# A layer kernel's first two stages as one block, half 0 of the tokens ahead of half 1

## The chip, the cores and the metric

The kernel runs on one core of one Trainium2 chip. The metric is device time in microseconds for one launch, the median of several runs. Before the change it is 1638.38 us (three runs, 1635.93 to 1639.02). The core has five engines that work beside each other, each through its own queue in order, and meet only through semaphores: TensorE (PE; PEld are its weight loads), VectorE (DVE), ScalarE (ACT), GpSimd (POOL) and SyncE (SP), which issues the DMAs.

## The reference

One layer on x of 2 x 512 tokens by 512, all in float32:

```python
xn = layernorm(x)
out = x + mamba2(xn) + ffn(xn)

# mamba2: 128 heads of 64, 8 groups of B and C with 128 states, chunks of 128 tokens
gate, hBC, dt = split(xn @ in_proj_w.T)
hs, B, C = split(silu(conv4(hBC) + conv_b))
dt = softplus(dt + dt_bias); A = -exp(A_log)
A_cs = cumsum over a chunk of A*dt
M = (C . B) * exp(A_cs[l] - A_cs[s])        # within a chunk, lower triangle
y = M @ (hs*dt) + (C @ carried state) * exp(A_cs) + D*hs
out_m = rmsnorm(y * silu(gate)) * norm_weight @ out_proj_w.T

# ffn
z = xn @ W.T + b
m = sum over 8 experts of p * (xn @ A_e) @ B_e      # rank 16 each
ffn = z + min(0.5 * |z| / (|m| + 1e-6), 1) * m
```

## The kernel before

The 1024 tokens are 8 chunks of 128 (TC), 4 per batch entry; a batch entry is called a half. Matmuls in near-float32 precision are made of three (mm3, L58 to L60): each operand is split into a high part (hi, by ScalarE) and a low part (lo, by VectorE or GpSimd), and hi x hi, hi x lo and lo x hi are summed. One projection of 128 rows for one half is 12 matmuls with 512 columns (project, L158).

There are four stages, each written as a block; at the end of a block all engines meet. The order on each engine is written by hand.

**Stage one** (L167 to L474). SyncE loads x and the small weights; GpSimd makes the masks ident, tri and after. VectorE measures mean and variance of all chunks and makes xn (normalize, L341 to L359); half 0 is normalized first, then all of half 1 is measured, then x_lo of half 0 (x_low, L334) and only then xn of half 1. TensorE turns xn (L419), ScalarE copies the turned xn to x_hi (L278), VectorE subtracts to x_lo (L338). TensorE computes dt of half 0, turns half 1, computes dt of half 1, then u, the low-rank product, of both halves (L416 to L434), turns dt back (L438), and makes z and m of the eight chunks (L440 to L450). Beside it VectorE does the softplus of dt as a chain of steps with 1024 elements per partition (L376 to L395), with the bias additions z_out(c) (L365) put between them; GpSimd adds x to each z (L267) as soon as z_done says so. ScalarE copies each m and squares m and z for the norms (L303 to L312). When dt_done comes (L395), TensorE makes the decays (L453) and the cumulative sums cst (L457), then the four fills of group 0 (L461 to L472): f = 0, 1 are C of both halves, f = 2, 3 are B. In between it turns cs (L466). VectorE combines z and m with gamma (L402 to L410) and SyncE stores x_plus_ffn, cs_rows and cs_grow.

**Stage two** (L525 to L683). Eight groups g. TensorE: ones products for whole (L580), then for each g the four fills of group g+1 and products(g), which are 6 transposes of B (L565) and 8 C.B products (L570). Each fill goes through ScalarE's first tap (tap_first, L502), VectorE's three further taps (taps_rest, L510), and ScalarE's silu (L614). VectorE keeps the turned B as b_tok (L648) and the masked products as cb (L652). ScalarE and GpSimd split the weights (split_hi L152, split_lo L156) that SyncE loads into one buffer w_raw (load_pair L142): each load waits for the split before it. GpSimd copies C (L678). A fill of group g waits until the convolution has read the bank of the fill four earlier (L554). At the end stand the first two fills of stage three.

**Stage three** (L686 on) loops over 64 tiles of 128 channels (fills, states, outputs L763 to L828), and stage four makes the output projection. Neither is touched.

Quoted, because the change moves exactly these waits:

```python
for c in range(TC):                       # GpSimd, stage one
    pool.wait_ge(z_done, c + 1)
    pool.tensor_tensor(xt[:, c], z_sb[:, c], xt[:, c], ALU.add).then_inc(zx_done, 1)
```

## Time and profile before

| | us |
|---|---|
| median of three runs | 1638.38 |
| profiled execution, time | 1636.83 |
| profiled execution, span | 1635.1 |
| TensorE busy | 1593.6 |
| VectorE, ScalarE, GpSimd busy | 1226.5, 1187.8, 811.4 |
| granted clock of TensorE, mean | 0.994 |

The span runs from the first to the last instruction; the launch adds 1.7 us. Times in rows are counted from the span's start. A timeline row gives start, duration, engine, line, operation, out<-in, shape and count; brackets hold the idle time ahead and what ended it.
### The profile page before, as it was taken

To read this page: it belongs to the slowest core of one execution; us is meant where nothing else is said; L and a number is where in the kernel's file an instruction comes from. 1 tells how busy PE (TensorE), PEld (TensorE's weight loads), DVE (VectorE), ACT (ScalarE), POOL (GpSimd) and SP (SyncE) were. 2 spreads that over 40 slices of the span, in tenths; PEclk is the share of its full clock that TensorE was granted. 3 is DMA by queue.
4 is the path that set the end of the run, shared out by engine and by line. 5 is a ranking of instruction groups with operands and counts; after the bars stand their busy time and mean duration, and the time that the engine had idled before them with its cause. 6 is when DMAs were issued, how large, how long until landed. Compare 5 with 4: busy or idle time off the path is not lost. (4 is left out here: it accounts for less than half of the span.)

```text
span 1635.1 us, 28547 instructions
## 1 busy us (share of the span) xinstructions
PE 1593.6 (97%) x10404; PEld 1347.1 (82%) x10404; DVE 1226.5 (75%) x2065; ACT 1187.8 (73%) x2323; POOL 811.4 (50%) x487
## 2 busy tenths in 40 slices
PE   5899999999999999999999999999997999999999
PEld 4578888888888888888888888888886888888887
DVE  5878867676767676767767676767677899888896
ACT  3454488888888888888888888888888454444442
POOL 3312267776767676767676767777775000000000
PEclk9999999999999999999999999999999999999999
DMA  3031055455555545464645454545456634443321
GB/s 138 1 109 46 26 188 187 168 177 179 174 182 166 189 159 196 152 204 151 204 149 206 143 207 148 199 157 191 165 182 222 241 142 155 155 139 112 136 103 52
DMA packets 125898, 253.41 MB, mean 155 GB/s; under 512 B 8768, under 2 KB 44736, under 8 KB 123584
## 3 DMA queue, kind: packets, MB, share of 16 engines
q1 hardware_dynamic: 125760, 251.59, 45.0%
q8 instruction: 84, 1.38, 0.3%
q14 instruction: 54, 0.44, 0.1%
HBM read 212.76 MB, written 38.80 MB: 154 GB/s over the span
## 5 line engine op out<-in xcount | busy, mean ns | idle before, releaser
L58 PE MATMUL bank<-x_hi,w_hi 128*128 128x512 f32 x1152 | 461.6, 401 | 1.3 <-DVE bc L510 1.3
L60 PE MATMUL bank<-x_hi,w_lo 128*128 128x512 f32 x1152 | 450.0, 391 | 0.0
L59 PE MATMUL bank<-x_lo,w_hi 128*128 128x512 f32 x1152 | 449.0, 390 | 0.0
L510 DVE SCALAR_TENSOR_TENSOR hs<-bank,par,hs 128x511 f32<-128x511 f32 (+2 forms) x384 | 287.2, 748 | 178.2 <-ACT hs L502 169.1
L838 ACT ACTIVATE em<-rows,cs_tok 128x128 f32<-128x128 f32 x1024 | 311.9, 388 | 3.2 <-DMA rows<-cs_rows 3.2
L988 POOL TENSOR_TENSOR cg<-grow,c_ch 128x768 f32<-128x768 f32 x128 | 295.3, 2326 | 4.0 <-DMA grow<-cs_grow 4.0
L156 POOL TENSOR_TENSOR w_lo<-w_raw,w_hi 128x1024 fp32r<-128x1024 f32 x73 | 222.7, 3050 | 143.8 <-ACT w_hi L152 143.8
L60 PEld LDWEIGHTS bank<-x_hi,w_lo 128*128 128x128 f32 x1152 | 216.7, 188 | 46.4
L58 PEld LDWEIGHTS bank<-x_hi,w_hi 128*128 128x128 f32 x1152 | 217.1, 188 | 42.2 <-issue 2.1
L59 PEld LDWEIGHTS bank<-x_lo,w_hi 128*128 128x128 f32 x1152 | 217.2, 189 | 40.3
L979 POOL TENSOR_TENSOR xw<-xd,to_end 128x384 f32<-128x384 f32 x128 | 103.9, 832 | 258.0 <-DVE xd L906 258.0
L915 DVE TENSOR_TENSOR em<-em,cb 128x1024 f32<-128x1024 f32 x128 | 186.5, 1457 | 3.1 <-ACT em L844 3.1
L804 PE MATMUL bank<-em,xd 128*64 128x128 f32 x2048 | 180.5, 276 | 1.8 <-DVE prev L929 1.0
L502 ACT ACTIVATE hs<-bank,par 128x512 f32<-128x512 f32 x128 | 98.7, 771 | 113.6 <-PE bank L60 113.6
L938 DVE SCALAR_TENSOR_TENSOR yg<-hs,par,bank 128x512 f32<-128x512 f32 x128 | 95.5, 747 | 112.0 <-PE bank L808 87.6
L996 POOL TENSOR_TENSOR yg<-yg,gate 128x512 f32<-128x512 f32 x128 | 164.0, 1303 | 3.1 <-DVE yg L938 3.1
L808 PE MATMUL bank<-cg,prev 128*64 128x128 f32 x1536 | 149.2, 273 | 0.0
L1104 ACT ACTIVATE rms<-rms 128x1 f32<-128x1 f32 x64 | 13.0, 203 | 180.0 <-DVE rms L1137 180.0
L804 PEld LDWEIGHTS bank<-em,xd 128*64 128x64 f32 x2048 | 121.5, 137 | 24.7 <-issue 23.6
L844 ACT ACTIVATE em<-em 128x1024 f32<-128x1024 f32 x128 | 134.9, 1054 | 0.0
L929 DVE SCALAR_TENSOR_TENSOR prev<-prev,whole,bank 128x64 f32<-128x64 f32 x512 | 115.4, 278 | 20.2 <-ACT prev L850 15.6
L1177 DVE TENSOR_REDUCE g_red<-g_sq 128x128 f32<-128x1024 f32 x64 | 126.6, 1978 | 0.0
(160 smaller groups left out, 2726.2 us busy)
## 6 DMA issues: line engine op xcount, KB each, us to landing
rows<-cs_rows SPq DMA_DIRECT2D x128, 512.0 KB, 5.0
grow<-cs_grow SPq DMA_DIRECT2D x128, 384.0 KB, 6.8
w_raw<-w_pairs SPq DMA_DIRECT2D x73, 512.0 KB, 4.9
gated<-yg SPq DMA_DIRECT2D x128, 256.0 KB, 6.1
g_raw<-gated SPq DMA_DIRECT2D x15, 2048.0 KB, 8.2
cb<-w_out SPq DMA_DIRECT2D x16, 1024.0 KB, 7.3
xt<-x SPq DMA_DIRECT2D x4, 512.0 KB, 5.4
x_plus_ffn<-cb SPq DMA_DIRECT2D x8, 256.0 KB, 2.1
```

The costliest lines, as they stand in the source:

```text
L58: pe.matmul(out, a_hi, b_hi, start=first, stop=False)
L59: pe.matmul(out, a_hi, b_lo, start=False, stop=False)
L60: return pe.matmul(out, a_lo, b_hi, start=False, stop=last)
L156: pool.tensor_tensor(w_lo[:, slot], w_raw[:], w_hi[:, slot].bitcast(F32), ALU.subtract).then_inc(ring["lo"], 1)
L510: dve.scalar_tensor_tensor(dst[:, back:], bank[:, 0:SEQ - back], now[:, TAPS - 1 - back:TAPS - back], dst[:, back:], ALU.mult, ALU.add).th ...
L804: last = pe.matmul(y_bank[b][bass.ts(h, HD), c], xd[:, b, c, bass.ts(h, HD)], em[:, b, h, c], start=True, stop=c == 0)
L808: last = pe.matmul(y_bank[b][bass.ts(h, HD), c], prev[:, b, c - 1, bass.ts(h, HD)], cg[:, b, h, c - 1], start=False, stop=True)
L838: act.activation(em[:, b, h, c], rows[:, b, h, bass.ts(c, CH)], ACT.Relu, scale=-1.0, bias=cs_at(t, b, c, h)).then_inc(s[DROPS[b]], 1)
L844: act.activation(em[:, b], em[:, b], ACT.Exp, scale=-1.0).then_inc(s["exp_done"], 1)
L915: dve.tensor_tensor(em[:, b].rearrange("p h c l -> p h (c l)"), em[:, b].rearrange("p h c l -> p h (c l)"), cb[:, b, q:q + 1].rearrange("p ...
L988: pool.tensor_tensor(cg[:, b].rearrange("p h c l -> p h (c l)"), grow[:, b], c_ch[:, t % G, b:b + 1].rearrange("p b c l -> p b (c l)").to_ ...
L996: pool.tensor_tensor(yg[:, b], yg[:, b], gate[:, t % 2, b], ALU.mult).then_inc(s["gated"], 1)
```

## The change

Stages one and two become one block, so the meeting of the engines between them is gone. What else is different, by engine:

- TensorE: 28 matmuls of ident with tri into bank 7 after the masks are ready, ahead of the first transposes (their result is not used). The order is then: turn half 0, dt and u of half 0, turn half 1, dt and u of half 1; dt waits for each x_lo by itself. After the z loop come the four fills of group 0, and then, between the fills of groups 0 and 1 and among those of group 1: decays, whole, cumulative sums and the turned cs.
- VectorE: chunks 4 and 5 are measured ahead of x_lo of half 0, chunks 6 and 7 behind it. gamma is computed between the first two convolutions. The copies of the turned B, the copy of cs and the last step of x_plus_ffn leave VectorE.
- ScalarE: takes these copies (keep_b, cs_rows) and the scaling of m by gamma (scale_m, in groups 1 to 4). The weight split of fa comes ahead of fw. The splits of the first two weight pairs move into the z loop.
- GpSimd: fw_lo waits for all of xn. The additions of x to z (plus_x) wait for dt_done, the additions of m (plus_m) are new here; both are spread over groups 0 to 3.
- SyncE: other order of loads, and the stores of x_plus_ffn between the weight loads of stage two.
- Memory: xt lies in the part of cb that the last four groups use, z and m have tiles of their own; cb of group 4 waits for ffn_ready.

Added lines, cut to the core (the removed ones are those of the kernel before; functions that are not shown, like z_out, taps_rest or the softplus steps, are the same):

```diff
+WARM = 28
...
+            xt = [cb[:, c // NC, NC + c % NC].rearrange("p c l -> p (c l)") for c in range(TC)]
...
+                xv = x.rearrange("(c p) d -> p c d", p=P)
+                for i in range(4):
+                    sp.dma_start(cb[:, i // 2, NC + 2 * (i % 2):NC + 2 * (i % 2) + 2].rearrange("p g c l -> p g (c l)"),
+                                 xv[:, 2 * i:2 * i + 2]).then_inc(x_loaded[i], 16)
+                sp.dma_start(wd[:], w_dt).then_inc(wd_loaded, 16)
+                sp.dma_start(fa[:], f_a).then_inc(fa_loaded, 16)
+                sp.dma_start(dtb, dt_bias).then_inc(columns_loaded, 16)
+                sp.dma_start(fp, f_p).then_inc(columns_loaded, 16)
+                sp.dma_start(fw[:], f_w).then_inc(fw_loaded, 16)
+                sp.dma_start(alg[:], a_log.partition_broadcast(P)).then_inc(rest_loaded, 16)
+                sp.dma_start(fb[:], f_bm).then_inc(rest_loaded, 16)
+                sp.dma_start(bias[:], f_b.partition_broadcast(P)).then_inc(rest_loaded, 16)
+                load_pair(sp, 0)
+                sp.dma_start(par[:], params).then_inc(rest_loaded, 16)
+                load_pair(sp, 1)
+                load_pair(sp, 2)
+                sp.wait_ge(rest_loaded, 64)
+                sp.wait_ge(cs_kept, 1)
+                sp.dma_start(cs_dram, cs_rows).then_inc(cs_stored, 16)
+                sp.wait_ge(grow_done, 1)
+                sp.dma_start(grow_dram, grow_rows).then_inc(grow_stored, 16)
+                for g in range(1, G):
+                    load_pair(sp, g + 2)
+                    for c in range(2 * (g - 1), min(2 * g, TC)):
+                        sp.wait_ge(ffn_ready, c + 1)
+                        sp.dma_start(ffn_dram[c * CH:(c + 1) * CH], m_sb[:, c]).then_inc(ffn_stored, 16)
+                sp.wait_ge(ffn_stored, 16 * TC)
+                sp.wait_ge(cs_stored, 16)
+                sp.wait_ge(grow_stored, 16)
...
+                for raw, hi, lo, k in ((wd, wd_hi, wd_lo, 1), (fa, fa_hi, fa_lo, 2), (fw, fw_hi, fw_lo, 3)):
+                    pool.wait_ge(hi1, k)
+                    if k == 3:
+                        pool.wait_ge(xn_ready, TC)
+                    pool.tensor_tensor(lo[:], raw[:], hi[:].bitcast(F32), ALU.subtract).then_inc(lo1, 1)
+                for w in range(2):
+                    split_lo(pool, w, w)
+                pool.wait_ge(dt_done, 1)
+
+                def plus_x(c):
+
+                    pool.wait_ge(z_done, c + 1)
+                    pool.wait_ge(zsq, c + 1)
+                    pool.tensor_tensor(xt[c], z_sb[c], xt[c], ALU.add).then_inc(zx_done, 1)
+
+                def plus_m(c):
+
+                    pool.wait_ge(m_scaled, c + 1)
+                    pool.wait_ge(zx_done, c + 1)
+                    pool.tensor_tensor(m_sb[:, c], m_sb[:, c], xt[c], ALU.add).then_inc(ffn_ready, 1)
+
+                for g in range(G):
+                    if g == 0:
+                        for c in range(4):
+                            plus_x(c)
+                    split_lo(pool, g + 2, g % 2)
+                    pool.wait_ge(act_done, g * 4 + 2)
+                    pool.tensor_copy(c_ch[:, bass.ds(g, 1)].rearrange("p g b c l -> p (g b) (c l)"),
+                                     bc[:, g % 2, 0].rearrange("p (b t) -> p b t", b=BATCH)[:, :, CH:]).then_inc(c_kept, 1)
+                    if g < 4:
+                        for c in range(4 + 2 * g, min(6 + 2 * g, TC)):
+                            plus_x(c)
+                        for c in range(2 * g, 2 * g + 2):
+                            plus_m(c)
+
...
+                ln_roots(0)
+                act.wait_ge(wd_loaded, 16)
+                act.activation(wd_hi[:], wd[:], ACT.Copy).then_inc(hi1, 1)
+                act.wait_ge(fa_loaded, 16)
+                act.activation(fa_hi[:], fa[:], ACT.Copy).then_inc(hi1, 1)
+                x_high(range(4))
+                ln_roots(1)
+                act.wait_ge(columns_loaded, 32)
+                dt_bias_added(0)
+                u_scaled(0)
+                x_high(range(4, 8))
+                act.wait_ge(fw_loaded, 16)
+                act.activation(fw_hi[:], fw[:], ACT.Copy).then_inc(hi1, 1)
+                dt_bias_added(1)
+                u_scaled(1)
+                act.wait_ge(rest_loaded, 64)
+                act.activation(alg[:], alg[:], ACT.Exp).then_inc(a_done, 1)
+                act.wait_ge(dve1, 1)
+                act.activation(mag, dtr[:], ACT.Abs).then_inc(mag_done, 1)
+                act.wait_ge(mag_done, 1)
+                act.activation(mag, mag, ACT.Exp, scale=-1.0).then_inc(mag_done, 1)
+                for c in range(TC):
+                    if c == 1:
+                        split_hi(act, 0, 0)
+                    if c == 4:
+                        split_hi(act, 1, 1)
+                    act.wait_ge(m_full, c + 1)
+                    act.activation(m_sb[:, c], bank[:, 6 + c % 2], ACT.Copy).then_inc(m_done, 1)
+                    act.wait_ge(m_done, c + 1)
+                    if c:
+                        act.wait_ge(zsq, c)
+                    act.activation(junk[:, 0], m_sb[:, c], ACT.Square, accum_out=norms[:, 1, c:c + 1]).then_inc(msq, 1)
+                    act.wait_ge(z_done, c + 1)
+                    act.wait_ge(msq, c + 1)
+                    act.activation(junk[:, 0], z_sb[c], ACT.Square, accum_out=norms[:, 0, c:c + 1]).then_inc(zsq, 1)
...
+                def scale_m(g):
+                    act.wait_ge(gam_ready, 1)
+                    for c in range(2 * g - 2, 2 * g):
+                        act.activation(m_sb[:, c], m_sb[:, c], ACT.Copy, scale=gam[:, 0, c:c + 1]).then_inc(m_scaled, 1)
+
+                def keep_b(g):
+                        act.wait_ge(turned, g * 2 + b + 1)
+                        act.activation(b_tok[:, b, :, bass.ds(g, 1), :].rearrange("p c g n -> p c (g n)"),
+                                       turn_bank[:, b, 0:(NC - 1) * CH].rearrange("p (c n) -> p c n", n=NS),
+                                       ACT.Copy).then_inc(turned_read, 1)
+
+                tap_bc(0, 0)
+                act.activation(warm[:], ident[:, 0:1], ACT.Exp)
+                for f in range(1, 4):
+                    tap_bc(0, f)
+                act.wait_ge(dec_full, 1)
+                for b in range(BATCH):
+                    act.activation(to_end[:, b], bank[:, 6 + b, 0:(NC - 1) * HEADS].rearrange("p (c h) -> p c h", h=HEADS), ACT.Exp).then_inc(decays, 1)
+                act.wait_ge(whole_full, 1)
+                for b in range(BATCH):
+                    act.activation(whole[:, b], turn_bank[:, b, HEADS:(NC - 1) * HEADS].rearrange("p (c h) -> p c h", h=HEADS), ACT.Exp).then_inc(decays2, 1)
+                tap_bc(1, 0)
+                csT = bank[:, 4:6].rearrange("p b t -> p (b t)")
+                act.wait_ge(cst_full, 1)
+                act.activation(cs_rows, csT, ACT.Copy).then_inc(cs_kept, 1)
+                act.activation(grow_rows, csT, ACT.Exp).then_inc(grow_done, 1)
+                split_hi(act, 2, 0)
+                tap_bc(1, 1)
+                silu(0, 0)
+                silu(0, 1)
+                act.wait_ge(cs_turned, 1)
+                act.activation(cs_tok[:], bank[:, 6:8].rearrange("p b (c h) -> p (b c) h", h=HEADS), ACT.Copy).then_inc(cs_ready, 1)
+                tap_bc(1, 2)
+                silu(0, 2)
+                silu(0, 3)
+                tap_bc(1, 3)
+                silu(1, 0)
+                silu(1, 1)
+                act.wait_ge(cs_stored, 16)
+                act.wait_ge(grow_stored, 16)
+                keep_b(0)
+                silu(1, 2)
+                scale_m(1)
+                silu(1, 3)
+                for g in range(2, G):
+                    tap_bc(g, 0)
+                    split_hi(act, g + 1, (g + 1) % 2)
+                    for f in range(1, 4):
+                        tap_bc(g, f)
+                        silu(g, f - 1)
+                    keep_b(g - 1)
+                    if g <= TC // 2:
+                        scale_m(g)
+                    silu(g, 3)
+                act.wait_ge(filled2, G * 4)
+                split_hi(act, G + 1, (G + 1) % 2)
+
+                for b in range(BATCH):
+                    act.wait_ge(s["filled"], at("filled", b))
+                    tap_first(act, hs[:, 0, b], hs_bank[:, b], par_of(0), s["tap0"])
+                keep_b(G - 1)
+                for b in range(BATCH):
+                    silu_hs(act, 0, 0, b)
+
...
+                for c in range(4):
+                    stats_of(c)
+                variance(0)
+                normalize(0)
+                for c in range(4, 6):
+                    stats_of(c)
+                x_low(0)
+                for c in range(6, 8):
+                    stats_of(c)
+                variance(1)
+                normalize(1)
+                x_low(1)
...
+                def keep(g):
+
+                    dve.wait_ge(cb_full, g + 1)
+                    if g == 4:
+                        dve.wait_ge(ffn_ready, TC)
+                    dve.tensor_tensor(cb[:, :, bass.ds(g, 1)].rearrange("p b g c l -> p b (g c) l"),
+                                      cb_bank[:].rearrange("p b (c l) -> p b c l", l=CH),
+                                      tri[:].rearrange("p (b c l) -> p b c l", b=1, c=1).to_broadcast([P, BATCH, NC, CH]),
...
+                conv_bc(0, 0)
+                dve.wait_ge(roots, 1)
+                link(dve.tensor_scalar(gam[:, 0], norm_r[:, 1], FFN_EPS, None, ALU.add))
+                link(dve.reciprocal(gam[:, 1], gam[:, 0]))
+                link(dve.scalar_tensor_tensor(gam[:, 0], norm_r[:, 0], CLAMP, gam[:, 1], ALU.mult, ALU.mult))
+                dve.tensor_scalar(gam[:, 0], gam[:, 0], 1.0, None, ALU.min).then_inc(gam_ready, 1)
+                for f in range(1, 4):
+                    conv_bc(0, f)
+                for g in range(1, G):
+                    for f in range(4):
+                        conv_bc(g, f)
+                    keep(g - 1)
+                for b in range(BATCH):
+                    conv(dve, 0, 0, b)
+                keep(G - 1)
+
...
+                def dt_fill(b):
+                    pe.wait_ge(lo1, 1)
+                    for k in range(KT):
+                        pe.wait_ge(xl_done, KT * b + k + 1)
+                        last = mm3(pe, bank[:, b], wd_hi[:, k], wd_lo[:, k], x_hi[:, k, bass.ts(b, SEQ)],
+                                   x_lo[:, k, bass.ts(b, SEQ)], k == 0, k == KT - 1)
...
+                pe.wait_ge(masks, 7)
+                for _ in range(WARM):
+                    pe.matmul(bank[:, 7, 0:P], ident[:], tri[:], start=True, stop=True)
+                turn_x(0)
+                dt_fill(0)
+                u_fill(0)
+                turn_x(1)
+                dt_fill(1)
+                u_fill(1)
+                pe.wait_ge(dtb_added, 2)
+                for c in range(TC):
+                    last = pe.transpose(bank[:, c // NC, bass.ts(c % NC, HEADS)], dt_by_head[:, bass.ts(c, CH)], ident[:])
+                last.then_inc(dt_turned, 1)
+                pe.wait_ge(lo1, 3)
+                pe.wait_ge(rest_loaded, 64)
+                for c in range(TC):
+                    tok = bass.ts(c, CH)
...
+                pe.wait_ge(dve1, 1)
+                pe.wait_ge(u_ready, 2)
+                for f in range(4):
+                    fill_bc(0, f)
+                pe.wait_ge(dt_done, 1)
+                pe.wait_ge(m_done, TC)
+                pe.wait_ge(z_done, TC)
+                for c in range(TC):
+                    last = pe.matmul(bank[:, 6 + c // NC, bass.ts(c % NC, HEADS)], after_diag[:], dtr[:, c], start=True, stop=True)
+                last.then_inc(dec_full, 1)
+                for b in range(BATCH):
+                    last = pe.matmul(turn_bank[:, b], ones[:], dtr[:, NC * b:NC * (b + 1)], start=True, stop=True)
+                last.then_inc(whole_full, 1)
+                fill_bc(1, 0)
+                pe.wait_ge(decays2, BATCH)
+                for c in range(TC):
+                    last = pe.matmul(bank[:, 4 + c // NC, bass.ts(c % NC, CH)], dtr[:, c], tri[:], start=True, stop=True)
+                last.then_inc(cst_full, 1)
+                fill_bc(1, 1)
+                pe.wait_ge(cs_kept, 1)
+                pe.wait_ge(decays, BATCH)
+                for c in range(TC):
+                    last = pe.transpose(bank[:, 6 + c // NC, bass.ts(c % NC, HEADS)], cs_rows[:, bass.ts(c, CH)], ident[:])
+                last.then_inc(cs_turned, 1)
+                for f in range(2, 4):
+                    fill_bc(1, f)
+                products(0)
+                for g in range(2, G):
+                        fill_bc(g, f)
+                    products(g - 1)
+                pe.wait_ge(ring["lo"], G + 1)
+                for b in range(BATCH):
+                    pe.wait_ge(taps, ((G - 1) * 4 + b + 1) * (TAPS - 1))
+                    project(pe, hs_bank[:, b], G % 2, 0, b).then_inc(s["filled"], 1)
+                products(G - 1)
```

## Rows read from the trace of the kernel before

**Rows 1.** The profile page, busy time of the engines (share of the span)

```profile
PE 1593.6 (97%) x10404; PEld 1347.1 (82%) x10404; DVE 1226.5 (75%) x2065; ACT 1187.8 (73%) x2323; POOL 811.4 (50%) x487
```

**Rows 2.** By stretch: from:to, length, busy us (instructions) per engine, clock, DMA share, GB/s

```profile
41.06:73.08 32.02, 30.61 (x112) 20.33 (x110) 29.25 (x21) 16.36 (x37) 11.79 (x6) 1.00 0.00 1
73.08:77.85 4.77, 0.00 (x1) 0.01 (x1) 4.70 (x5) 1.93 (x5) 2.18 (x1) 1.00 0.00 0
...
112.10:200.10 88.00, 88.00 (x468) 75.36 (x466) 74.98 (x103) 42.28 (x61) 22.24 (x14) 1.00 0.12 40
...
210.00:1635.00 1425.00, 1412.56 (x9551) 1200.35 (x9549) 1069.01 (x1856) 1091.03 (x2164) 755.38 (x445) 1.00 0.49 167
```

**Rows 3.** Timeline of TensorE, first 41 us: start, duration, instruction, idle time ahead

```profile
11.68 3.65 PE L419 MATMUL bank<-ident,xn 128*128 128x128 f32 x16 [11.68 <-DVE xn L358]
17.92 0.76 PE L58 MATMUL bank<-x_hi,wd_hi 128*128 128x512 f32 x1 [2.60 <-DVE x_lo L338]
18.48 0.63 PE L59 MATMUL bank<-x_lo,wd_hi 128*128 128x512 f32 x1
18.91 0.63 PE L60 MATMUL bank<-x_hi,wd_lo 128*128 128x512 f32 x1
...
25.64 2.44 PE L419 MATMUL bank<-ident,xn 128*128 128x128 f32 x16 [2.26 <-DVE xn L358]
29.60 0.77 PE L58 MATMUL bank<-x_hi,wd_hi 128*128 128x512 f32 x1 [1.52 <-DVE x_lo L338]
```

**Rows 4.** By stretch, short ones, for the granted clock (last but two columns)

```profile
26.00:27.00 1.00, 1.00 (x11) 1.00 (x10) 0.03 (x1) 0.66 (x2) 0.00 (x0) 1.00 0.00 0
27.00:28.00 1.00, 1.00 (x6) 0.68 (x4) 1.00 (x2) 0.91 (x2) 0.00 (x0) 0.50 0.00 0
34.00:35.00 1.00, 1.00 (x6) 0.82 (x5) 0.00 (x0) 0.40 (x1) 0.00 (x0) 1.00 0.83 332
205.00:207.50 2.50, 2.50 (x7) 2.00 (x6) 1.32 (x3) 0.00 (x0) 1.62 (x2) 0.50 0.96 284
```

**Rows 5.** Timeline of VectorE, first 42 us

```profile
9.62 1.91 DVE L358 TENSOR_SCALAR xn<-xt,mv,ln 128x512 f32<-128x512 f32 x4
11.45 0.68 DVE L346 BATCH_NORM_STATS2 stats<-xt 128x6 f32<-128x512 f32 x1
...
15.30 2.48 DVE L338 TENSOR_TENSOR x_lo<-bank,x_hi 128x512 fp32r<-128x512 f32 x4
...
18.49 7.10 DVE L358 TENSOR_SCALAR xn<-xt,mv,ln 128x512 f32<-128x512 f32 x4
...
41.06 1.23 DVE L372 COPY dtr<-bank 128x1024 f32<-128x1024 f32 x1 [11.61 <-PE bank L438]
```

**Rows 6.** Timeline of GpSimd, fw_lo

```profile
18.80 4.65 POOL L261 TENSOR_TENSOR fw_lo<-fw,fw_hi 128x2048 fp32r<-128x2048 f32 x1 [5.44 <-ACT fw_hi L287]
```

**Rows 7.** Groups of VectorE instructions from 41 to 79 us

```profile
L388 DVE SCALAR_TENSOR_TENSOR xn<-xn 128x1024 f32<-128x1024 f32 x7 | 12.5, 1779 | 0.1
...
L391 DVE SCALAR_TENSOR_TENSOR xn<-xn 128x1024 f32<-128x1024 f32 x1 | 1.2, 1215 | 0.0
```

**Rows 8.** Timeline of TensorE from 77 to 100 us

```profile
77.85 3.49 PE L453 MATMUL bank<-dtr,after 128*128 128x128 f32 x16 [4.77 <-DVE dtr L395]
81.13 2.18 PE L457 MATMUL bank<-tri,dtr 128*128 128x128 f32 x16
...
98.72 0.47 PE L58 MATMUL bank<-x_hi,w_hi 128*128 128x512 f32 x1 [1.30 <-DVE bc L510]
99.03 0.39 PE L59 MATMUL bank<-x_lo,w_hi 128*128 128x512 f32 x1
99.26 0.39 PE L60 MATMUL bank<-x_hi,w_lo 128*128 128x512 f32 x1
```

**Rows 9.** Timeline of VectorE at the end of stage two

```profile
200.94 1.01 DVE L648 TENSOR_SCALAR b_tok<-bank 128x384 f32<-128x384 f32 x2
```

**Rows 10.** Timeline of TensorE at the start of stage three

```profile
203.41 1.06 PE L784 MATMUL bank<-ident,hs 128*128 128x128 f32 x8 [3.11 <-PEq L683]
```

622 lines of the change are left out of this document (213 added, 409 removed).

## The prediction

> **What bounds the kernel now.** I read the busy times first: TensorE is busy 97% of the span [rows 1]. The view by stretch then says where the other 3% lies. After 210 us TensorE is busy 1412.6 of 1425 us [rows 2]; nothing there is touched, so whatever the front of the kernel gains or loses moves the end one for one. The six repeats of stage two from 112.1 to 200.1 us have no idle time of TensorE at all [rows 2]; they keep their matmuls. What is left to gain is before 112.1 us and at the seams: TensorE's timeline of the first 41 us (late start, waits, doubled spacing of matmuls), the hole from 73.1 to 77.9 us, and the end of stage two. So the forecast is a schedule of TensorE from 0 to about 92 us, and each station of it is set against the same one of before. "Group n" is one of the eight pairs of B and C that stage two makes.
>
> **Start and the 28 mask matmuls.** The masks are ready near 2.5 us, and TensorE begins real work at 11.68 us, when the first half of xn is there [rows 3]; that time is set by loads and VectorE, which the change leaves alone up to there. The 28 new matmuls (fp32, 128x128) lie in this idle stretch. Their price: eight of the same kind, the decays (two instructions each), took 3.49 us, mostly at half clock, and the next eight 2.18 us after it had risen [rows 8]; so 0.44 us each at the low clock and 0.24 at the high one. All low: 28 x 0.44 = 12.3 us, from 2.5 to 14.8 us, which would push the first transposes back by 3.2 us. All but nothing of it high: 6.7 us, done at 9.2. What the clock did before: the dt matmuls from 17.92 us on are 0.43 us apart (18.48, 18.91) [rows 3], which is the low level (the granted clock's column says 1.00 there, it seems to have no record yet), at 26 us it is high, at 27 low, at 34 high again [rows 4]. So it rose 5 to 8 us after the dense work from 17.92, and some 4 us after that from 29.60. With a rise after 4, 6 or 8 us, 9, 14 or 18 of the 28 are slow, and they end at 2.5 + 4 + 19 x 0.24 = 11.1, 11.9 or 12.9 us. I take no delay (the ends: 0 and 3.2).
>
> The Trainium skill ("TensorE: Matmul & The Clock Gate", Part 1, What's actually happening) says that low is the default and activity releases the clock, and that the moment of the change varies from run to run. By that rule the sum stays as it is with some tenths of scatter; the two rises above agree, one later than the other.
>
> **Half 0 ahead of half 1.** Before, VectorE measured all of half 1 before the four x_lo of half 0 (15.30 us) [rows 5], TensorE idled 2.60 us, and the dt product of half 0 ran at half clock from 17.92. Now only chunks 4 and 5 (1.9 us) stand ahead of x_lo. Transposes at the high clock: about 1.8 us instead of 3.65 [rows 3], 11.7 to 13.5; VectorE is then at 13.3, four x_lo of 0.62 us [rows 5] to 15.8, and dt of half 0, which now waits for each x_lo alone, ends at 17.1. The low-rank product u of half 0 (12 matmuls of 0.23 us [rows 8], 2.8 us) follows at once, to 19.9: it was done after half 1 and now fills TensorE's wait.
>
> VectorE: chunks 6 and 7 to 17.7, small steps to 18.9, then the four xn of half 1. These took 7.10 us before, against 1.91 for half 0 [rows 5]; beside them GpSimd ran fw_lo for 4.65 us [rows 6] and fa_lo. The change has GpSimd wait with fw_lo until all xn are done, and moves the ScalarE step ahead of it. So xn is complete at 18.9 + 1.9 = 20.8 instead of 25.6: 4.8 us, the largest single piece of the start. Bounds: 1.91 and 7.10. I take 1.91, since nothing is queued on GpSimd there.
>
> The Trainium skill ("SBUF — State Buffer", Two separate sides) says that VectorE and GpSimd share one port pair as an exclusive lock, the later one blocking fully. By a lock the gain is all of 5.2 us, by mere sharing of bandwidth it would be perhaps half; the row, four instructions stretched by about one GpSimd instruction, agrees with the lock.
>
> Half 1: transposes 20.8 to 22.7, x_lo behind them to 24.5, dt to 25.4, u to 28.2, the eight transposes of dt to 29.1, VectorE's copy of dt starts at 29.2 instead of 41.06 [rows 5]. Of these 11.9 us, 4.8 are xn, 5 the two dt products at the high clock (24 matmuls x 0.2), and the rest is u moved into a wait. The cost side: fw_hi now comes after x_hi of half 1 on ScalarE, to 25.4, and fw_lo takes 4.7 us to 30.1; TensorE waits 1 us for it before the z loop. That is the new late one here.
>
> **The z loop** (eight z and eight m products, softplus chain beside it). It is 32.0 us long now, 41.06 to 73.08 [rows 2], 4.1 per chunk, because VectorE puts the z additions between the steps of the softplus, and GpSimd's eight x additions block VectorE: the seven L388 have a mean of 1779 ns, where L391, the same form, takes 1215 unblocked [rows 7]. The change moves these additions past the end of the softplus (GpSimd waits for dt_done), and puts only two weight splits of 2.4 us there. TensorE alone needs 3.67 us per chunk. VectorE's chain without blocking ends near 61, and z_out of each chunk falls 0 to 0.4 us behind what TensorE wants. So the loop runs from 30.2 to about 60.4 us, 30.2 long; if the splits block as much as the additions did it stays 32.0, to 62.2. I take 60.4, against 73.1: 12.7 us earlier, of which 1.8 are this uncertain. ScalarE gets two weight splits in this loop (1.05 us each), inside 2 us of idle per chunk; free.
>
> **The seam between the stages.** Before, TensorE waited 73.1 to 77.85 us for the end of the softplus [rows 2] and its clock fell, so that the decays took 3.49 us instead of 1.94 [rows 8]. Now group 0's four fills (10.9 us) stand there, 60.4 to 71.3, and dt_done at 61 to 62 is long past. All of the 4.8 us of waiting goes, and 1.6 of clock. The block border goes (0.4 us), and so does the wait of 1.30 us before group 1's first fill at 98.72 [rows 8], since group 1's fills now have group 0's convolutions far behind them. What is hidden: ScalarE's last squares, root and table (to 65.5) delay the first tap by 2.5 us, but TensorE first needs that tap's buffer back at 75. Moved pieces on TensorE's queue: decays to 73.2, whole to 75.1, fill 1.0 to 77.9, cumulative sums to 79.8 (decays2 is done near 76.5), fill 1.1 to 82.6, transposes of cs (cs_kept near 81) to 83.4, fills 1.2 and 1.3 to 88.9. ScalarE has the dense list here: cs copy, exponential, split, tap, one table load, two silus, cs_tok, tap, two silus; summed from 79.9 it ends at 89.2, so products(0) starts 0.5 us late. Range of that wait: 0 to 3. Products(0) ends and fill 2.0 starts at 91.8 instead of 112.05. Counted from 77.85: 34.2 us before; now 31.4 from 60.4. Seam in all: 4.8 + 2.8 = 7.6.
>
> **Groups 2 to 7** stay at their 13.3 us. ScalarE takes over the two B copies (0.9 us) and, in four groups, two m scalings (1.2): from a group's last fill to the next group's first, 5.1 us, it has 4.4 us of work, so no tap is late. GpSimd gets additions of x and m, 4 x 1.3 in four groups. Queued behind them is split_lo for the group after next: it ends some 10.6 us after the last fill and is wanted 15.6 us after. SyncE's weight loads are queued behind ffn_ready in the same way, with more room. VectorE loses work. Cost nothing, with 5 us of cover per group. The x and m stores move from the border into these groups, where DMA is nearly idle.
>
> **End of stage two.** The border waits for VectorE: two B copies at 200.94 (1.01 us) [rows 9], then cb, end near 203.1, TensorE starts at 203.41 [rows 10]. The copies leave VectorE; ScalarE's last silu ends at about the same time as cb. Gain 1.0 us (0 to 1.3).
>
> **Sum.** 12.7 + 7.6 + 1.0 = 21.3 us. The profiled execution of before took 1636.83 us (span 1635.1), so 1615.5; the median of the three runs is 1638.38, 1.5 above it, so 1617.1 for the median.
>
> **Rivals.** (a) The clock stays or falls low in the start: the mask matmuls end before it rises, or the waits up to 1 us between 13.5 and 30 us let it fall. For it: it fell at 27 us, after a wait of 2.3 us ahead of the transposes at 25.64 [rows 3, 4]. Against: the new waits are at most 1 us. Price: the mask tail 3.2, plus dt and u of half 0 at 0.43 instead of 0.23, some 2.5 to 5: 6 to 8 us in all, 1623 to 1625. (b) The shorter wait at the second border (2.3 instead of 3.3 us) keeps the clock up through stage three's first matmuls, which ran at half clock for some 3.4 us [rows 4]: up to 1.7 more, 1615.4; but VectorE's em is ready only when TensorE gets there, so mostly nothing. (c) The dense ScalarE list around groups 0 and 1 costs more than summed (each wait 0.2 us more, or cs stores late ahead of keep_b): 2 to 5 us at products(0) and (1), 1619 to 1622. (d) Slower: the moved m and x work turns GpSimd into the bound of the four groups: split_lo waits behind m additions, these behind ScalarE's scaling, and SyncE's next load behind both. It decides only when that chain grows by more than 5 us per group; every us beyond costs 4 us in all, and to lose all 21 it must grow by over 10 us. At 11 us: 1617.1 + 4 x 6 = 1641. Against: GpSimd's longest blocked addition was 2.2 us, four of them add 3.7 only. (e) The new order does nothing because TensorE catches up anyway: excluded by 12.4 us of idle in 1425 later [rows 2].
>
> **Chances.** Forecast as summed, 1615 to 1619.5: 0.60. (a) 0.13, (b) 0.09, (c) 0.14, (d) 0.02, others 0.02. The range runs from 1612.5 (all bounds low: 1.7 of clock, z loop at TensorE's own pace, no wait at products(0)) to 1624.5 (most of (a) and (c)). A difference under 0.2%, 3.3 us, can't be told from no change: faster 0.96, same 0.02, slower 0.02.
>
> **What would show it.** Mask matmuls 0.44 apart, then 0.24, ending by 12 us; xn of half 1 in about 2 us; the dt copy at 29; the z loop's end at 60 to 62; no idle of TensorE from there but under 1 us before products(0); fill 2.0 at 92; stage three's first transpose near 182. A dt copy after 32, or matmuls 0.43 apart after 12 us, is (a); idle ahead of a tap or of products is (c); TensorE waiting for w_lo is (d).

## The result, and the profile after

The changed kernel takes 1616.07 us (median of four runs, 1615.95 to 1616.13) against 1638.34 us before beside it: a ratio of 0.9867, 95% interval 0.985 to 0.9884, 1.3% faster. The forecast was 1617.1 us. The profiled execution of after took 1616.02 us against 1636.83, so 20.8 us less where the sum said 21.3; the medians differ by 22.3 us here, and by 23.3 and 21.6 in two later series. The agreement is partly luck: the start missed by 2.4 us, and two later terms gave most of that back.

The page of after, span and busy times:

```profile
span 1614.2 us, 28676 instructions
...
PE 1593.4 (99%) x10460; PEld 1350.7 (84%) x10460; DVE 1206.4 (75%) x2040; ACT 1199.6 (74%) x2348; POOL 818.2 (51%) x495
```

Busy time of TensorE is the same 1593 us as in [rows 1], and idle time went from 42 to 21 us. But the mask matmuls are 8.2 us of that busy time. Without them the real work is 8.4 us shorter than before, mostly since more of it ran at the high clock, and TensorE's wait for real work is 12.5 us shorter. By stretch (columns as in [rows 2]):

```profile
62.90:93.50 30.60, 30.60 (x164) 25.68 (x163) 19.96 (x31) 21.28 (x34) 10.77 (x8) 1.00 0.14 52
93.50:181.00 87.50, 87.50 (x464) 74.83 (x464) 65.82 (x85) 51.48 (x83) 34.98 (x24) 1.00 0.19 61
...
190.00:1614.20 1424.20, 1412.68 (x9553) 1200.64 (x9551) 1069.74 (x1856) 1092.15 (x2167) 756.67 (x445) 1.00 0.49 168
```

From the end of the z loop at 62.9 us to the border TensorE has no idle time. From fill 2.0 to the end of the last product it is 88.3 us, 93.23 to 181.5, as before (112.05 to 200.3).

The timeline of TensorE at the start, against [rows 3]:

```profile
2.50 8.24 PE L642 MATMUL bank<-tri,ident 128*128 128x128 f32 x56 [2.50 <-POOL after_diag L328]
13.53 3.35 PE L621 MATMUL bank<-ident,xn 128*128 128x128 f32 x16 [2.78 <-DVE xn L535]
...
23.32 1.97 PE L621 MATMUL bank<-ident,xn 128*128 128x128 f32 x16 [0.84 <-DVE xn L535]
...
32.60 0.50 PE L59 MATMUL bank<-fw_hi,x_hi 128*128 128x512 f32 x1 [0.41 <-POOL fw_lo L334]
```

The mask matmuls ran from 2.50 to 10.74 us, but then TensorE waited 2.78 us for VectorE: the first transposes begin at 13.53, not at 11.68. In the short stretches the granted clock tells the rest:

```profile
12.00:13.00 1.00, 0.00 (x0) 0.00 (x0) 1.00 (x2) 0.00 (x0) 1.00 (x1) 0.99 0.79 304
14.00:16.00 2.00, 2.00 (x12) 2.00 (x11) 1.75 (x5) 1.06 (x2) 0.00 (x0) 0.50 1.01 407
17.00:18.00 1.00, 1.00 (x6) 0.82 (x5) 0.98 (x2) 0.51 (x1) 0.00 (x0) 1.00 0.00 0
```

It fell during that wait and came back after 16 us, so the first transposes took 3.35 us (1.97 for the second set at 23.32). Why xn was late stands in the timelines of VectorE and GpSimd, against [rows 5, 6]:

```profile
9.65 3.83 DVE L535 TENSOR_SCALAR xn<-cb,tiny 128x512 f32<-128x512 f32 x4
...
21.35 1.91 DVE L535 TENSOR_SCALAR xn<-cb,tiny 128x512 f32<-128x512 f32 x4
...
32.22 1.22 DVE L558 COPY dtr<-bank 128x1024 f32<-128x1024 f32 x1 [5.09 <-PE bank L651]
...
63.52 1.23 DVE L581 SCALAR_TENSOR_TENSOR dtr<-dt,alg 128x1024 f32<-128x1024 f32 x1
```

```profile
10.53 1.27 POOL L334 TENSOR_TENSOR wd_lo<-wd,wd_hi 128x512 fp32r<-128x512 f32 x1 [8.08 <-ACT wd_hi L386]
11.75 1.45 POOL L334 TENSOR_TENSOR fa_lo<-fa,fa_hi 128x512 fp32r<-128x512 f32 x1
27.96 4.58 POOL L334 TENSOR_TENSOR fw_lo<-fw,fw_hi 128x2048 fp32r<-128x2048 f32 x1 [14.77 <-ACT fw_hi L396]
```

xn of half 0 took 3.83 us instead of 1.91; wd_lo and fa_lo of GpSimd lie on top of it, from 10.53 to 13.2. xn of half 1 took 1.91 us instead of 7.10, as forecast, and fw_lo follows later. The z loop then runs from 32.60 to 63.0. The softplus steps inside it, against [rows 7]:

```profile
L574 DVE SCALAR_TENSOR_TENSOR xn<-xn 128x1024 f32<-128x1024 f32 x7 | 10.0, 1433 | 0.1
...
L577 DVE SCALAR_TENSOR_TENSOR xn<-xn 128x1024 f32<-128x1024 f32 x1 | 1.2, 1215 | 0.0
```

1433 ns instead of 1779. Then the moved pieces, against [rows 8]:

```profile
73.73 1.95 PE L701 MATMUL bank<-dtr,after_diag 128*128 128x128 f32 x16
...
80.00 1.95 PE L709 MATMUL bank<-tri,dtr 128*128 128x128 f32 x16
...
93.23 0.47 PE L59 MATMUL bank<-x_hi,w_hi 128*128 128x512 f32 x1
```

The decays take 1.95 us instead of 3.49, and the first fill of group 2 starts at 93.23 instead of 112.05. Last the second border, VectorE and TensorE, against [rows 9, 10]:

```profile
182.13 1.21 DVE L594 TENSOR_TENSOR cb<-bank,tri 128x1024 f32<-128x1024 f32 x1
```

```profile
183.68 1.94 PE L831 MATMUL bank<-ident,hs 128*128 128x128 f32 x8 [2.18 <-PEq L730]
...
198.54 0.66 PE L851 MATMUL bank<-em,xd 128*64 128x128 f32 x8
```

All stations in one table (us in the trace; "forecast" from the prediction's text, the last two derived from its sum):

| station | before | forecast | after | off by |
|---|---|---|---|---|
| first transposes | 11.68 | 11.7 | 13.53 | +1.8 |
| copy of dt | 41.06 | 29.2 | 32.22 | +3.0 |
| z loop begins | 40.78 | 30.2 | 32.60 | +2.4 |
| z loop ends | 73.08 | 60.4 | 62.98 | +2.6 |
| fill 2.0 | 112.05 | 91.8 | 93.23 | +1.4 |
| stage three begins | 203.41 | 182.2 | 183.68 | +1.5 |
| end of span | 1635.1 | 1613.8 | 1614.2 | +0.4 |

### The profile page after: what moved, and what is told of

Read it like the earlier page. It is cut to its first block and busy times, and to the rows that moved or that the text cites. A ratio compares the mean times of both kernels' runs of the same rounds, so it can differ in the third digit from the quotient of the medians.

```text
span 1614.2 us, 28676 instructions
## 1 busy us (share of the span) xinstructions
PE 1593.4 (99%) x10460; PEld 1350.7 (84%) x10460; DVE 1206.4 (75%) x2040; ACT 1199.6 (74%) x2348; POOL 818.2 (51%) x495
## 5 line engine op out<-in xcount | busy, mean ns | idle before, releaser
L976 DVE SCALAR_TENSOR_TENSOR prev<-prev,whole,bank 128x64 f32<-128x64 f32 x512 | 115.3, 277 | 17.4 <-ACT prev L897 12.5
```

## The experiments

Whole times of the changed kernel scatter by up to 3.6 us, so each run is read first at two places in its trace that scatter less: the copy of dt, and the first transposes of stage three. For the changed kernel three profiles give 32.22, 31.70 and 32.35 us for the copy and 183.68, 183.16 and 183.80 us for the transposes; "183.5" below is the middle of the latter. A single profile can't tell less than about 0.4 us there. The stretch between the two places is far steadier: it is 151.43 to 151.47 us in all nine profiles whose code is that of the changed kernel from the copy of dt on (before: 162.35). So the scatter at stage three's start comes from ahead of the copy, and the price of an edit behind the copy is read best from this stretch.

**The changed kernel again** (twice, same code).

> The changed kernel once more, as the measure for the runs beside it. The theory that its front is now the same in every execution expects 1616.1 us within 0.3, though the kernel before scattered over 3 us. A rival, that the 1.2 us which stages three and four gave beside the forecast were chance, expects some runs near 1617.

> The changed kernel again, for the comparison with the next one on the same chip. Two things scatter in it so far: whether the clock falls at the start of stage three (no fall: the first output matmul 13.3 us after the first transpose, with a fall 14.9), and the loads there. Expected 1614.5 to 1616.1 us.

1614.48 us (1612.52 to 1616.10; ratio 0.986, 0.9843 to 0.9877) and 1615.17 us (1613.52 to 1615.97; 0.9866, 0.9851 to 0.9881). The first median lies below what both the theory and its rival expected, so the narrow 1615.95 to 1616.13 of the first series was chance. One source of the scatter shows in the traces, the granted clock at 185 us, first in after and then in same_again, with TensorE's timeline of the latter:

```profile
185.00:186.00 1.00, 1.00 (x5) 0.90 (x4) 0.54 (x2) 0.13 (x1) 0.00 (x0) 0.50 0.78 186
```

```profile
185.00:186.00 1.00, 1.00 (x6) 0.83 (x5) 1.00 (x3) 0.00 (x0) 0.32 (x1) 1.00 0.88 270
```

```profile
183.16 1.07 PE L831 MATMUL bank<-ident,hs 128*128 128x128 f32 x8 [2.19 <-PEq L730]
...
196.44 0.66 PE L851 MATMUL bank<-em,xd 128*64 128x128 f32 x8
```

The wait at the border is the same (2.18 and 2.19 us), yet in one execution the clock falls and in the other not, and the first output matmul comes 14.86 or 13.28 us after the first transpose. Eight of fourteen profiles (before included) show 14.8 to 15.0 us, the others 13.2 to 14.0; two of these, before_fw_late and b_copies_dve, kept the clock even after 3.10 and 3.11 us. Of the 1.6 us only part reaches the end: from that matmul to the end of the span the executions without a fall take 1416.2 to 1420.1 us, those with one 1415.5 to 1416.8.

**GpSimd's first two subtractions held back.**

```diff
-                    if k == 3:
-                        pool.wait_ge(xn_ready, TC)
+                    pool.wait_ge(xn_ready, TC if k == 3 else NC)
```

> GpSimd also holds wd_lo and fa_lo back until the four xn of half 0 are written. Theory (these two, now ahead in time, blocked VectorE: xn took 3.83 us where it took 1.91 before, and this is the larger part of the 3.0 us by which the copy of dt came later than forecast): xn takes 1.9 us, the first transposes start at 11.6 instead of 13.5 us, the wait after the mask matmuls shrinks to 0.9 us, so the clock stays high too; copy of dt at 29 to 29.5, in all 2.5 to 3.3 us less: 1612.8 to 1613.6. Rival (the loads of x, still running, slowed xn, not GpSimd): xn stays at 3.8 us and the time at 1616.1.

> GpSimd's wd_lo and fa_lo held back behind xn of half 0, once more. In the trace its stage three began 1.9 to 2.4 us earlier than in the changed kernel, but the medians differed by only 0.7 us. Theory (the difference at stage three's start reaches the end, the rest was chance of the clock there): 1.5 to 2.5 us less than the changed kernel beside it, 1612.3 to 1614 us. Rival (stage three or four takes it back): 0.7 us or less.

1613.77 us (1613.44 to 1615.13; ratio 0.9858, 0.9843 to 0.9873), and in the second series 1613.50 us (1612.92 to 1613.64; 0.9856, 0.9842 to 0.9871) beside 1615.17 for the changed kernel. TensorE, VectorE and GpSimd of hold_5:

```profile
2.50 7.89 PE L641 MATMUL bank<-tri,ident 128*128 128x128 f32 x56 [2.50 <-POOL after_diag L328]
11.61 1.97 PE L620 MATMUL bank<-ident,xn 128*128 128x128 f32 x16 [1.22 <-DVE xn L534]
```

```profile
9.64 1.91 DVE L534 TENSOR_SCALAR xn<-cb,tiny 128x512 f32<-128x512 f32 x4
...
29.75 1.23 DVE L557 COPY dtr<-bank 128x1024 f32<-128x1024 f32 x1 [5.10 <-PE bank L650]
```

```profile
11.71 1.28 POOL L333 TENSOR_TENSOR wd_lo<-wd,wd_hi 128x512 fp32r<-128x512 f32 x1 [9.26 <-DVE xn L534]
```

With nothing on GpSimd, xn takes 1.91 us, transposes begin at 11.61 and run at the high clock (1.97 us), and dt is copied at 29.75 (29.82 in the first profile): the 29.2 of the forecast within 0.6. How much of the gain is the lock and how much the clock, two other runs with the changed kernel's front tell. The first transposes of old_seam:

```profile
13.46 1.97 PE L621 MATMUL bank<-ident,xn 128*128 128x128 f32 x16 [2.98 <-DVE xn L535]
```

Here, and in b_copies_dve after a wait of 1.64 us, the clock stayed up although xn was late, and dt was copied at 31.61 and 31.75 us. So GpSimd's two subtractions cost 1.9 us at the copy, and the low clock of the first transposes, where it came, up to 0.7 more.

Stage three begins at 181.20 and 181.27, 2.3 us earlier. The loads are issued alike in both versions, so they are not the cause. At the end 0.7 us were gained in one series and 1.7 in the other, between the two theories, since the scatter is as large. The intervals of the ratios overlap, so that this version beats the changed kernel is shown in the trace, not in the whole times.

**The mask matmuls**: none, 40, and none in the version above.

```diff
-WARM = 28
+WARM = 0
```

> No matmuls on masks. Theory A (they bring the clock up early and the first work profits, though the clock fell again at 13 us during the wait of 2.8 us): the first transposes stay at 13.5 us, the low clock lasts from there until 5 to 8 us later instead of until 16.4, so dt and part of u of half 0 run 0.43 apart; of these VectorE's work up to 23.3 us hides all but 1 to 2 us: 1617 to 1618.5 us. Theory B (they gained nothing, as the clock had fallen anyway): 1616.1.

> 40 matmuls on masks instead of 28, which fills TensorE until 10.7 + 12 x 0.24 = 13.6 us, where xn of half 0 comes. Theory (the clock fell at 13 us because of the wait of 2.8 us): it now stays high, the first 16 transposes take 1.8 instead of 3.35 us, and with ScalarE's and VectorE's steps behind them dt of half 0 is 1.5 us earlier; xn of half 1 waits for VectorE's x_lo of half 0, so up to 1.5 us reaches the end: 1614.6 to 1615.5. Rival (the first transposes are paced by something else, or VectorE hides them): 1616.1.

> As the kernel ahead, without matmuls on masks. Their removal alone moved stage three's start by only 0.2 to 0.7 us, while VectorE was late with xn and x_lo. Theory (their worth is hidden behind VectorE's late xn): now, with xn at 11.6 us, transposes and dt of half 0 run at the low clock, 3.65 + 5.1 instead of 1.8 + 3.0 us, u may end after xn of half 1, and stage three starts 1.5 to 3 us later than in the kernel ahead (182.8 to 184.3 in the trace). Rival (VectorE's chain from x_lo to xn of half 1 hides the low clock in any case): under 0.8 us.

TensorE of masks_40 and of hold_no_masks:

```profile
2.50 11.75 PE L642 MATMUL bank<-tri,ident 128*128 128x128 f32 x80 [2.50 <-POOL after_diag L328]
14.08 1.91 PE L621 MATMUL bank<-ident,xn 128*128 128x128 f32 x16
```

```profile
11.36 3.65 PE L620 MATMUL bank<-ident,xn 128*128 128x128 f32 x16 [11.36 <-DVE xn L534]
```

Without masks: 1616.91 us (ratio 0.9875, 0.986 to 0.989), stage three at 183.85 against 183.5. The whole time is 2.4 us over that of same_again, but 0.8 over that of the first series; the rest of the 2.4 lies in the scatter. With 40: 1617.54 us (0.988, 0.9866 to 0.9895). The transposes begin 0.5 us late behind the masks but take 1.91 us, and stage three begins at 183.29, 0.2 us earlier and no earlier than in same_again. The gain in time that the first theory expected isn't there; the longer time came behind that station, where TensorE waited 2.3 us for em early in stage three. Without masks and without the lock: 1614.81 us (0.985 to 0.988), stage three at 181.71 against 181.2. So 28 masks are worth 0.3 to 0.5 us at that station in both versions, about the least that single profiles can tell. The copy of dt bounds it: 32.40 without masks, 31.61 to 32.35 in the six profiles with 28, depending on whether the clock fell in the wait. Without the lock it is 20.98 us from the start of xn of half 0 to the copy without masks and 20.11 with them, so 0.9 us; xn itself happened to start 0.3 us earlier in the run without.

My expectation of 1.5 to 3 us in the last run was wrong; its rival (under 0.8) is right at the station and about right with that early start taken off. I had priced the dt product of half 0 at the low clock too. But only the transposes ran low (3.65 us): the matmuls of dt behind them were already 0.23 us apart, so the transposes brought the clock up as the masks would have. VectorE then hides what is left: TensorE is ready for xn of half 1 0.83 us early with masks and 0.69 us early without.

**One wait in the kernel before.**

```diff
                         pool.wait_ge(hi1, k)
+                        if k == 2:
+                            pool.wait_ge(xn_ready, TC)
```

> The kernel before with one wait more: GpSimd holds fw_lo back until all xn are written. Theory of the lock: the four xn of half 1 take 1.9 instead of 7.10 us, so TensorE turns half 1 at 20.4 instead of 25.64 us, but dt of half 0 at the low clock now ends at 23.4, so it starts at 23.4; dt and u follow 2.2 us earlier, and z begins 2 to 3 us earlier unless fa_lo (ready near 26.5) is late: 1635 to 1636.5 us against 1637.7. Rival (xn was slow for its own reasons, such as loads): xn stays at 7.1 us and the time too.

1632.28 us (nine runs, 1630.15 to 1633.09) against 1636.78: ratio 0.9971, 0.9961 to 0.998. VectorE and TensorE:

```profile
18.55 1.92 DVE L360 TENSOR_SCALAR xn<-xt,mv,ln 128x512 f32<-128x512 f32 x4
...
35.87 1.22 DVE L374 COPY dtr<-bank 128x1024 f32<-128x1024 f32 x1 [9.69 <-PE bank L440]
```

```profile
198.82 1.07 PE L786 MATMUL bank<-ident,hs 128*128 128x128 f32 x8 [3.10 <-PEq L685]
```

xn of half 1 takes 1.92 us (7.10 in [rows 5]), dt is copied at 35.87 instead of 41.06, and stage three begins 4.6 us earlier. That one wait is worth 4.5 us of the change's 22, in whole times too. It brought more than the 2 to 3 us expected, since the clock took another course in this execution. The matmuls of dt of half 0 started 0.23 us apart and fell to 0.43 at 19.3 us; the transposes of half 1 began at 22.04 instead of 25.64, and dt of half 1 behind them ran at the high clock, which it did not before. So the 4.5 us are the lock and what the clock gave back with it; the trace of one execution doesn't split them. xn of half 1 was there at 20.5, so VectorE was no longer what TensorE waited for.

**The x additions back in the z loop.**

```diff
+                for w in range(2):
+                    split_lo(pool, w, w)
+                    for c in range(4 * w, 4 * w + 4):
+                        plus_x(c)
                 pool.wait_ge(dt_done, 1)
```

with the later calls of plus_x and the old two splits taken out.

> The changed kernel with GpSimd's eight additions of x back in the z loop. Theory of the lock: VectorE's steps of 1.2 us become 2.2 where an addition runs, the chain from the copy of dt to dt_done grows from 32.5 to 35 or 37 us, and the z loop from 30.3 to 31.5 to 32.2 us; group 0's fills hide the later dt_done, so 1 to 2 us reach stage three's start (184.5 to 185.7) and the end: 1616 to 1618. Rival (TensorE paces the loop): loop stays 30.3 us, no change of the end.

1619.34 us (1618.35 to 1619.47; ratio 0.9894, 0.9879 to 0.9909). VectorE's softplus steps and TensorE's last m:

```profile
L571 DVE SCALAR_TENSOR_TENSOR xn<-xn 128x1024 f32<-128x1024 f32 x7 | 14.0, 2000 | 0.1
```

```profile
64.70 1.02 PE L662 MATMUL bank<-fb,ut 128*128 128x512 f32 x2
```

Each of the seven steps takes 2000 ns, the chain from the copy of dt (31.68) to dt_done 38.8 us instead of 32.5, and the z loop is 33.7 us long and ends at 65.7 instead of 62.5 in same_again, where dt was copied at 31.70. Stage three begins at 186.43; from the copy of dt to there it is 154.75 us instead of 151.46, so 3.3 us later. The lock theory holds, at more than its size (3.3 us for the 1 to 2 expected, a chain of 38.8 for 35 to 37): both the additions and the weight splits block, and TensorE's banks wait for z_out behind them (1.63 us before the last chunk).

**Group 0's fills behind the decays again.**

```diff
-                for f in range(4):
-                    fill_bc(0, f)
                 pe.wait_ge(dt_done, 1)
...
                 last.then_inc(whole_full, 1)
+                for f in range(4):
+                    fill_bc(0, f)
                 fill_bc(1, 0)
```

> The changed kernel with group 0's four fills behind the decays and whole, as before, instead of ahead of them. Theory (the softplus chain, now 32 us from the copy of dt, ends 1.9 us after TensorE's last z and m): TensorE waits about 1.9 us for dt_done, so only 1.9 of the 4.8 us that the hole once had come back; the clock stays high, so stage three starts 1.9 to 2.5 us later (185.1 to 186.2 in the trace instead of 183.2 to 183.7) and the time is 1616.5 to 1618.5 us. Rival (the whole hole is hidden by the order alone, as the forecast booked it): 4 to 5 us more, 1619 to 1621.

1618.99 us (1617.98 to 1623.84; ratio 0.9903, 0.9886 to 0.992). TensorE:

```profile
64.88 2.02 PE L699 MATMUL bank<-dtr,after_diag 128*128 128x128 f32 x16 [2.52 <-DVE z_upper L554]
```

TensorE waits 2.52 us, where it waited 4.77 before, and from the copy of dt (31.61) to stage three's start at 185.79 it is 154.18 us, 2.7 more. The clock stays up (the decays take 2.02 us). Not all of this is the old hole. The wait ends with VectorE's last bias addition, which comes behind dt_done (64.14):

```profile
62.91 1.23 DVE L581 SCALAR_TENSOR_TENSOR dtr<-dt,alg 128x1024 f32<-128x1024 f32 x1
64.05 0.68 DVE L554 TENSOR_TENSOR z_upper<-bank,bias 128x512 f32<-128x512 f32 x1
```

The changed kernel waits for all of z ahead of the decays; the kernel before waited there for dt_done alone. Less these 0.6 us, the wait for dt_done is the 1.9 expected. So the order of the fills is worth 2.1 us, or 2.7 with the wait for z, and the rest of the 4.8 had already gone with the shorter softplus chain. The median lies between the theory's and the rival's range and decides nothing.

**The copies of B on VectorE again.** ScalarE's keep_b is taken out, and VectorE's keep gets

```diff
+                    for b in range(BATCH):
+                        dve.wait_ge(turned, g * 2 + b + 1)
+                        dve.tensor_scalar(b_tok[:, b, :, bass.ds(g, 1), :].rearrange("p c g n -> p c (g n)"),
+                                          turn_bank[:, b, 0:(NC - 1) * CH].rearrange("p (c n) -> p c n", n=NS),
+                                          1.0, None, ALU.mult).then_inc(turned_read, 1)
```

> The changed kernel with the copies of the turned B on VectorE again. Theory: groups 0 to 7 keep their 13.3 us, only the border grows, stage three's first transposes start 3.1 us after the last matmul instead of 2.2: 0.9 us more in the trace; the whole time moves by 0.9 plus up to 1.7 by the clock, which falls after the longer wait in every run, 1615.5 to 1618. Rival (ScalarE's extra work cost something in the groups): stage three starts at the same time or earlier.

1617.90 us (1616.64 to 1619.16; ratio 0.9887, 0.9872 to 0.9901). TensorE:

```profile
184.13 1.07 PE L827 MATMUL bank<-ident,hs 128*128 128x128 f32 x8 [3.11 <-PEq L726]
```

The wait at the border is 3.11 us instead of 2.19, 0.9 us as expected, and nothing else moved: the cumulative sums began at 79.51 us (79.49 in same_again). The extra work of ScalarE costs nothing in the groups. The clock did not fall after this longer wait, against the expectation's "in every run".

**The old order of the halves.**

```diff
                 dt_fill(0)
-                u_fill(0)
                 turn_x(1)
                 dt_fill(1)
+                u_fill(0)
                 u_fill(1)
```

with x_low(0) of VectorE behind all measurements and u_scaled(0) of ScalarE behind dt_bias_added(1).

> The changed kernel with the order of the halves as before: VectorE measures chunks 4 to 7 ahead of x_lo of half 0, and u of half 0 stands behind dt of half 1 again. Theory (u filled a wait of TensorE, and fw_lo, ready at 32.5 us, caps what this can bring): the copy of dt comes 2 to 2.8 us later (34 to 34.8), the z loop starts 1 to 1.5 us later (33.6 to 34), and stage three starts 1 to 1.6 us later (184.5 to 185.2); 1615.8 to 1617.5 us. Rival (the order of the halves brought the whole 2.8 us of u): 2.8 us later at each.

1617.03 us (1616.16 to 1618.63; ratio 0.9877, 0.986 to 0.9893). TensorE:

```profile
33.92 1.04 PE L649 MATMUL bank<-ident,dt 128*128 128x128 f32 x8
...
37.59 1.02 PE L663 MATMUL bank<-fb,ut 128*128 128x512 f32 x2
```

The transposes of dt come 2.7 us later (33.92 against 31.2), the first m 2.0 us later (37.59 against 35.6), and stage three begins at 186.46, 2.9 us later. The rival was right: u's whole 2.8 us come back. From the copy of dt (34.99) to there it is 151.47 us, as in the changed kernel, so all of the cost lies ahead of the copy; against the two profiles of the changed kernel in which the clock fell ahead of 14 us, as it did here, it is 2.7 to 2.8 us. The loop begins only 2 us later, but its pace is set by z_out between the softplus steps, and these start from the copy of dt.

## Why the prediction came out as it did

- **Start, wrong.** The step that failed: that the time of the first transposes "is set by loads and VectorE, which the change leaves alone up to there". The change leaves VectorE alone but not GpSimd. Before, wd_hi waited for three loads and wd_lo began at 12.08 us, after xn; now it waits for one, and wd_lo and fa_lo begin at 10.53, inside xn. The copy of dt missed by 3.0 us: 1.9 are these two subtractions, 0.6 the clock that fell in the longer wait, and 0.5 were there in the hold run too (29.75 for the 29.2 forecast). The z loop began 2.4 us late. The price of the lock was known from xn of half 1; I didn't ask which GpSimd work had moved under xn of half 0.
- **Lock and clock.** Four xn took 7.10 us beside fw_lo and 1.91 without it, 1.91 and 3.83 without and with wd_lo and fa_lo, and a softplus step 1215 ns alone and 2000 on average beside the additions. The Trainium skill ("SBUF — State Buffer", Two separate sides) has VectorE and GpSimd share a port pair as an exclusive lock; the trace agrees in both directions. With equal waits at the border the clock fell in one execution and not in the next. The Trainium skill ("TensorE: Matmul & The Clock Gate", Part 1, What's actually happening) has the moment of a change vary from run to run; the trace agrees.
- **Rise of the clock.** Nearly right: the masks ended at 10.74 us, 0.4 before the forecast's 11.1 to 12.9. That the clock then stays up was not: against rival (a) stood that the new waits are at most 1 us, and the first was 2.78, since xn was late. By the prediction's own signs (a dt copy after 32 us) rival (a) came in part: the clock was low from about 13 to 16.4 us. It cost some 0.6 us and not the 6 to 8 priced, because only the transposes ran low. The long low stretch that its price stood for came in no run and stays untested.
- **xn of half 1 and the halves.** Right: 1.91 us, and u's 2.8 us fill a wait, shown by halves_old.
- **The z loop.** Right: 30.4 us long against 30.2. The other end, 32.0, was for splits that block as much as the additions had; they did so less (1433 ns on average against 1779). With both in the loop it is 33.7.
- **The seam.** In sum 1.1 us better than forecast: fill 2.0 comes 30.3 us after the loop's end, not 31.4. The wait of 0.5 us before products(0) didn't come, the other 0.6 are spread over the moved pieces, and the block lost no time elsewhere. But the 4.8 us were booked to the order of the fills alone; by old_seam that gave 2.1 to 2.7, the shorter chain the rest.
- **Groups 2 to 7 and the border.** Right: no cost, and 0.9 us for 1.0.
- **Stages three and four.** Forecast as unchanged; from stage three's first transpose to the end of the span they took 1430.5 us in this profile, 1431.7 before, and 1429.4 to 1433.5 in the others of the changed front. That 1.2 us is scatter and hid part of the start's miss. Rival (b), a clock that stays up at the border, is real, but it comes and goes with the execution and not with the length of the wait.

What the single pieces bring at stage three's start, of some 20 us: fw_lo behind xn 4.6 (measured in the kernel before, the clock's part in it), the x additions 3.3, the halves 2.8, the fills' place 2.1 to 2.7, the B copies 0.9, the masks 0.3 to 0.5. The remaining 5 us or so were not tried one by one; the trace places 1.5 in the decays' clock and 1.7 in the waits at the old block border, and the pieces overlap.

## What to carry to other kernels

When an instruction of GpSimd moves, list the VectorE instructions that it now lies beside, in both directions: one semaphore wait that kept a subtraction of 4.6 us off four normalizations was worth 4.5 us, with what the clock gave back, and two shorter ones that slipped under the others cost 1.9. An idle hole in one engine has two cures, something to fill it or a shorter chain behind it, and their gains don't add. Matmuls that only keep the clock up bring little where another engine sets the pace, here under 1 us. And an interval between two stations of one trace can be steadier by far than either station: here 0.04 us against 0.6.

## What the runs showed of the hardware

TensorE's clock fell after waits of 2.2 us in some executions and not after 3.1 us in two others; at the start it fell in or just behind waits of 2.1 and 2.8 us (same_again, after) and not with one of 3.0 (old_seam). For these waits the length alone did not decide, and what did is not shown. The granted clock's column gives 1.00 at the start of an execution although matmuls of 512 columns are 0.43 us apart; the distance of the starts is the safer reading there. VectorE's reciprocal took 3.34 us beside one of GpSimd's additions (at 49.19 us in the kernel before) as well as beside a weight split or alone, while the normalizations and the steps with two inputs from SBUF were lengthened.
